# A selective-scan and feed-forward kernel: the first drive in halves, joint drives and more joint weighings on GpSimd, and a new order of the work

### Which function is being tuned?

```python
xn = layernorm(x)                                   # the outer norm
# the state-space branch, on xn
xh = layernorm(xn) * ln_g + ln_b                    # 512 x 256
xi, z = split(xh @ W_in)                            # 512 channels each
u = silu(causal_conv(xi, conv_w, 4 taps) + conv_b)
dt_lo, Bm, Cm = split(u @ W_xp)                     # 16, 16 states, 16 states
delta = softplus(dt_lo @ W_dt + dt_bias)
for t in range(512):                                # 512 channels x 16 states
    h = h * exp(delta[t] * A) + (delta[t] * u[t]) * Bm[t]
    y[t] = sum over states of h * Cm[t]
branch = ((y + u * D_skip) * silu(z)) @ W_out + xn
# the feed-forward branch, on xn, weights int32 / 127
ffn = (silu(xn @ Wg.T) * (xn @ Wu.T)) @ Wd.T
out = x + branch + ffn
```

### Which lines change?

- The first drive (step 0) is made in two halves, one for each state. The first half waits for the first spread row alone and goes ahead of the first half scan; the second half stands behind that half scan.
- In row 0 GpSimd convolves the second tile of channels instead of the first.
- Seven times, two drives of GpSimd in one tile are made by one instruction (DRIVE_JOINED marks the earlier one; it is made together with the next GpSimd drive, at that one's place).
- There are 27 joint weighings in place of 18, most of them of other steps.
- Four tiles have other kinds of steps; the number of GpSimd's drives stays 46.
- Every number of the four plans and of DRIVE_SPOTS is another; shown are a few lines of the first plan.

```diff
--- before.py
+++ after.py
@@ -35,161 +35,163 @@
...
-    ("STATS", 0): (None, None, -139.9, None), ("RSTD", 0): (None, None, None, -108.5),
...
-    ("SPREAD", 1): (-66.2, 2, None, None), ("SPREAD", 2): (-62.5, 2.2, None, None),
...
-    ("SPREAD", 3): (-47.6, 3.9, None, None), ("SOFT", 0): (None, -37.2, None, None),
...
-    ("XSILU", 1): (None, -51.7, None, None), ("XSILU", 2): (None, -47.5, None, None),
...
+    ("STATS", 0): (None, None, -155.9, None), ("RSTD", 0): (None, None, None, -80.9),
...
+    ("SPREAD", 0): (-73.3, 1.3, None, None), ("SPREAD", 1): (-64.7, 2.1, None, None),
...
@@ -241,22 +243,28 @@
 POOL, SBUF, PSUM = "psd"
 STEP_KINDS = [
     ["ddddddpd", "ddpdpddp", "pdpdppdp", "sdsdpdpd"],
-    ["pdpddspd", "dpddpddp", "ppddpddd", "ddpdpdpd"],
-    ["sdsdppdp", "dspdsdpd", "ppdpdsdp", "pdpdpdpd"],
-    ["dpsdpdsd", "pddpdpds", "dsdppdpd", "sdpdpdsd"],
+    ["pdpdsdsp", "dpddpddp", "pdpdpddd", "ddpdpdpd"],
+    ["sdsdppdp", "dpsdsdpd", "ppdpdsdp", "pdpdpdpd"],
+    ["sdpdpsds", "pddpdpds", "dsdppdpd", "sdpdpdsd"],
 ]
 DRIVE_SPOTS = [
-    [[-1, 0, 1.5, 2.5, 3, 4.5, 4, 6], [7, 8, 4.5, 10, 6.5, 12.5, 13.5, 11.5], [13.5, 15.5, 15, 18.5, 15, 17, 20, 17], [23, 23, 23.5, 25, 24, 28, 25.5, 29]],
-    [[-3, 0.5, -3, 2.5, 3.5, 4.5, 4, 5], [7, 5.5, 8, 10.5, 9.5, 11.5, 13, 12], [14, 15, 17.5, 18.5, 17.5, 19, 21, 22], [23.5, 24, 21.5, 26, 25, 28.5, 27, 30.5]],
-    [[-0.5, -0.5, 1.5, 1.5, -0.5, 1, 3, 3.5], [7.5, 8, 6.5, 9, 9, 11.5, 8, 13.5], [10, 14, 17, 15, 19.5, 19.5, 20, 17], [18.5, 23, 20.5, 26, 25.5, 28, 28, 30.5]],
-    [[-1, -4, 0.5, 1, 0, 3, 5.5, 5.5], [5.5, 7.5, 9.5, 6.5, 11, 7.5, 13.5, 13.5], [15, 15.5, 17, 15, 15.5, 20, 17, 22], [23, 23, 23, 26.5, 23.5, 28, 28, 30]],
+    [[-1, 0, 1.5, 2, 3.5, 4, 3.5, 6], [7, 8.5, 5.5, 10, 8, 12, 13, 10.5], [10.5, 16, 13.5, 17.5, 14, 16, 20.5, 17.5], [23, 23, 23.5, 26, 24, 28.5, 26.5, 30]],
+    [[-2.5, -0.5, -0.5, 1.5, 2, 4, 4.5, 3], [7, 6.5, 8.5, 10, 9, 11, 13, 11.5], [11.5, 16, 13, 18, 13, 20, 21.5, 22], [23.5, 24, 21, 25.5, 24.5, 28, 25, 29.5]],
+    [[-1, -1, 1, 1, -1, 0.5, 4, 2], [6.5, 6.5, 6.5, 9, 9.5, 11, 9.5, 13.5], [9.5, 13, 17, 15.5, 19, 20, 20.5, 16], [20.5, 23.5, 20.5, 26, 24.5, 28, 27.5, 30]],
+    [[-1, -0.5, -1.5, 1, -0.5, 4, 4, 5], [1.5, 7.5, 9.5, 5, 10.5, 9, 13, 13], [15.5, 15.5, 17, 15.5, 17.5, 19.5, 19.5, 22.5], [23.5, 23.5, 23.5, 26.5, 25, 28, 28.5, 30.5]],
 ]
-POOL_CONV = [(0, 0)]
+POOL_CONV = [(1, 0)]
 WEIGH_JOINED = [
-    ["....j..j", ".....j..", ".......j", "......j."],
-    ["j.....j.", "..j.j..j", ".j......", ".......j"],
-    ["...j..j.", "......j.", ".....j.j", "....j..j"],
-    ["........", "j.j.....", ".j......", ".j.j...."],
+    [".j....j.", ".j.j.j..", "..j.j...", "j.j....."],
+    ["j..j..j.", ".j......", "j..j..j.", ".j......"],
+    ["...j.j..", "j....j..", ".....j..", "j......."],
+    ["........", "j.j...j.", ".j......", "........"],
+]
+DRIVE_JOINED = [
+    ["........", "........", "j.......", "........"],
+    ["........", "........", "..j.....", "....j..."],
+    ["........", "........", "j.......", "j......."],
+    ["..j.....", "........", "...j....", "........"],
 ]
 
 
@@ -323,6 +331,16 @@
     joined[-2] = False
     for g in range(1, NB * STEPS):
         joined[g] = joined[g] and not joined[g - 1]
+
+
+    drive_marks = [mark for row in DRIVE_JOINED for tile in row for mark in tile]
+    with_earlier, taken_along = {}, set()
+    for g in range(NB * STEPS):
+        later = next((a for a in range(g + 1, g - g % PAIRS + PAIRS) if by_pool[a]), None)
+        if drive_marks[g] == "j" and by_pool[g] and g not in with_earlier and later is not None:
+            with_earlier[later] = g
+            taken_along.add(g)
+
 
 
     before_of, last_in = [], {True: -1, False: -1}
@@ -440,7 +458,7 @@
         decay_made, drive_made, pool_drive_made = sem("decay_made"), sem("drive_made"), sem("pool_drive_made")
         scanned, weighted, last_weighted, summed = sem("scanned"), sem("weighted"), sem("last_weighted"), sem("summed")
         gated, last_turned, last_copied = sem("gated"), sem("last_turned"), sem("last_copied")
-        first_decayed = sem("first_decayed")
+        first_decayed, first_b_filled, first_driven = sem("first_decayed"), sem("first_b_filled"), sem("first_driven")
         spilled, reloaded, stored = sem("spilled"), sem("reloaded"), sem("stored")
 
         x_v = x.rearrange("b (t p) d -> b p t d", p=P)
@@ -696,6 +714,8 @@
                         r = bc_row(pair) + 2 * part + j
                         last = pe.matmul((y_du if i == 1 else decay_p)[:, j, :], eye[:, r:r + 1].to_broadcast([P, P]),
                                          xp_rows[:, :], start=True, stop=True)
+                        if i == j == 0:
+                            last.then_inc(first_b_filled, 1)
                     last.then_inc(spread_filled, 1)
                 elif name == "WARM":
 
@@ -1093,10 +1113,15 @@
                 else:
                     for n_spare, fills in enumerate(spare_fills):
                         dve.wait_ge(drained[BANKS + n_spare], fills)
+                if g == 0:
+                    dve.wait_ge(du_made, 1)
+                    dve.wait_ge(first_b_filled, 1)
+                    nc.vector.tensor_tensor(drive[:, 0:1, :], du(0), decay_p[:, 0:1, :], ALU.mult).then_inc(first_driven, 1)
+                    return
                 if g < EARLY:
                     dve.wait_ge(du_made, 1)
                     dve.wait_ge(spread_filled, g + 1)
-                    du_from, b_from = du(0), (decay_p if g == 0 else y_du)[:, :, :]
+                    du_from, b_from = du(0), y_du[:, :, :]
                 else:
                     if tile == 0:
                         wait_bc(dve, b, pair, 0)
@@ -1112,7 +1137,9 @@
 
             def scan(b, s):
                 g = STEPS * b + s
-                if by_pool[g]:
+                if g == 0:
+                    dve.wait_ge(first_driven, 1)
+                elif by_pool[g]:
                     dve.wait_ge(pool_drive_made, pool_before[g] + 1)
                 else:
                     dve.wait_ge(drive_made, own_before[g] + 1)
@@ -1123,6 +1150,9 @@
                 if g == 0:
                     dve.wait_ge(first_decayed, 1)
                     nc.vector.tensor_tensor_scan(h[:, 0, 0, :], decayed[:, 0, :], driven[:, 0, :], 0.0, ALU.mult, ALU.add)
+                    dve.wait_ge(spread_filled, 1)
+                    nc.vector.tensor_tensor(drive[:, 1:2, :], du(0), decay_p[:, 1:2, :], ALU.mult).then_inc(drive_made, 1)
+                    dve.wait_ge(drive_made, 1)
                     dve.wait_ge(decay_made, 1)
                     nc.vector.tensor_tensor_scan(h[:, 0, 1, :], decayed[:, 1, :], driven[:, 1, :],
                                                  0.0, ALU.mult, ALU.add).then_inc(scanned, 1)
@@ -1232,18 +1262,24 @@
                 nc.gpsimd.tensor_tensor(hs, hs, BC[:, n + 1 - steps:n + 1, 2:2 + states, :], ALU.mult).then_inc(weighted, steps)
 
             def pool_drive(g):
+                if g in taken_along:
+                    return
                 b, s = divmod(g, STEPS)
                 tile, pair = divmod(s, PAIRS)
                 n, _ = bc_slot(b, pair)
+                first = with_earlier.get(g, g)
+                steps, apart = (1, 1) if first == g else (2, g - first)
                 if g >= H_RING:
                     pool.wait_ge(summed, g - H_RING + 1)
                 elif g == H_RING - 1:
                     pool.wait_ge(spilled, 16)
                 pool.wait_ge(du_made, CT * b + tile + 1)
                 if tile == 0:
-                    wait_bc(pool, b, pair, 0)
-                nc.gpsimd.tensor_tensor(h[:, g % H_RING, :, :], du(tile).to_broadcast([P, 2, L]),
-                                        BC[:, n, 0:2, :], ALU.mult).then_inc(pool_drive_made, 1)
+                    for with_pair in sorted({first % PAIRS, pair}):
+                        wait_bc(pool, b, with_pair, 0)
+                nc.gpsimd.tensor_tensor(h[:, first % H_RING:g % H_RING + 1:apart, :, :],
+                                        du(tile)[:, None, :, :].to_broadcast([P, steps, 2, L]),
+                                        BC[:, n - (g - first):n + 1:apart, 0:2, :], ALU.mult).then_inc(pool_drive_made, steps)
 
             nc.gpsimd.memset(W_t[:, :, :], 0.0).then_inc(step_weights_cleared, 1)
             nc.gpsimd.memset(power[:, :, :], -0.5).then_inc(power_made, 1)
```

More of the change, by code:

```diff
@@ L53 @@
[L53 to L63, removed]
@@ L75 @@
-    ("TAP", 5): (None, None, -36.9, None), ("TAP", 6): (None, None, -38, None), ("TAP", 7): (None, None, -33.6, None),
-    ("TAP", 8): (None, None, -29.5, None), ("TAP", 9): (None, None, -30, None),
-    ("TAP", 10): (None, None, -25.7, None), ("TAP", 11): (None, None, -21, None),
+    ("STATS", 0): (None, None, -155.9, None), ("RSTD", 0): (None, None, None, -80.9),
+    ("NORM", 0): (None, None, -52.2, None), ("XN", 0): (None, None, -127.7, None),
```

(101 more changed lines are left out.)

75 lines of the change are left out of this document (removed), and 93 rows, old and new, of tables (FIRST_PLAN, LAST_PLAN, SECOND_PLAN, THIRD_PLAN).

### Where does the old version spend its time?

One profiled execution on the slowest core, in us unless ns is written; L12 is line 12 of the kernel. 1 busy time (PEld: TensorE's weight loads), 2 busy tenths in 40 slices (PEclk: granted clock), 3 DMA queues, 4 the chain that ended last, 5 costly groups with the idle time before them and its releaser, 6 DMA issues.

```text
span 487.4 us, 6350 instructions; the slowest of 8 cores (483.5 to 487.4 us)
## 1 busy us (share of the span) xinstructions
PE 455.1 (93%) x2184; PEld 328.2 (67%) x2184; DVE 454.4 (93%) x362; ACT 371.2 (76%) x549; POOL 430.7 (88%) x185
## 2 busy tenths in 40 slices
PE   7989979999999998989799887999999999999997
PEld 6436756676568876576457755767657886667885
DVE  4668999899999999999999999999899999999994
ACT  3799998779996689599699687779898664675530
POOL 2307999999899999969899999999989999999991
PEclk9888886888888889999999999888888888888889
DMA  7768301001585511001398510100393902000001
GB/s 183 253 144 311 135 0 44 1 0 45 142 252 178 184 43 45 0 2 43 88 235 255 180 44 1 44 1 0 67 260 100 327 25 67 0 0 1 2 0 44
DMA packets 21120, 45.64 MB, mean 94 GB/s; under 512 B 1744, under 2 KB 11856, under 8 KB 21088
## 3 DMA queue, kind: packets, MB, share of 16 engines
q1 hardware_dynamic: 20800, 44.98, 31.1%
q10 hardware_dynamic: 288, 0.26, 0.2%
HBM read 39.99 MB, written 5.24 MB: 93 GB/s over the span
## 4 chain that ended last, share of the span: by engine, by line
PE 51%; DVE 14%; POOL 13%; issue 11%; ACT 9%; DMA 1%; DVEq 0%; SPq 0%; POOLq 0%; ACTq 0%
PE y_du L724 15%; PE general L583 12%; PE general L590 12%; POOL h L1232 9%; DVE h L1136 8%; POOL h L1245 3%; PE general L623 3%; PE general L612 3%; DVE drive L1106 3%; ACT L750 3%; PE general L636 2%; ACT decay L940 2%; ACT decay_p L940 2%; DVE CPRE L1023 1%; PE general L665 1%
## 5 line engine op out<-in xcount | busy, mean ns | idle before, releaser
L1232 POOL TENSOR_TENSOR h<-h,BC 128x1024 f32<-128x1024 f32 (+1 forms) x110 | 296.0, 2715 | 11.3 <-DVE h L1136 11.3
L724 PEld LDWEIGHTS y_du<-eye,h 128*128 128x128 f32 x1024 | 132.0, 153 | 38.9 <-issue 22.3
L724 PE MATMUL y_du<-eye,h 128*128 128x128 f32 x1024 | 147.7, 299 | 8.6 <-POOL h L1232 6.0
L1136 DVE TENSOR_TENSOR_SCAN h<-decay,drive 128x1024 f32<-128x1024 f32 x66 | 150.3, 2277 | 1.9 <-DVE drive L1106 0.6
L1136 DVE TENSOR_TENSOR_SCAN h<-decay_p,h 128x1024 f32<-128x1024 f32 x60 | 136.4, 2274 | 3.7 <-issue 2.0
L940 ACT ACTIVATE decay_p<-DELTA,negA 128x511 f32<-128x511 f32 x120 | 77.8, 680 | 33.3 <-DVE h L1136 32.9
L940 ACT ACTIVATE decay<-DELTA,negA 128x511 f32<-128x511 f32 x136 | 89.7, 711 | 0.7 <-DVE h L1136 0.6
L1106 DVE TENSOR_TENSOR drive<-y_du,BC 128x1024 f32<-128x1024 f32 x66 | 80.4, 1219 | 2.3 <-ACT y_du L890 1.5
L750 ACT ACT_TABLE_LOAD x50 | 64.2, 1283 | 2.5 <-PEq L1313 1.7
L1245 POOL TENSOR_TENSOR h<-YGT,BC 128x1024 f32<-128x1024 f32 x26 | 61.3, 2367 | 0.0
L583 PE MATMUL general<-XNT,W_u 128*128 128x512 f32 x96 | 52.1, 678 | 3.1 <-DVE HG L1039 3.0
(11 more groups left out here) (104 smaller groups left out, 447.8 us busy)
## 6 DMA issues: line engine op xcount, KB each, us to landing
BC<-rows_out SPq DMA_DIRECT2D x60, 512.0 KB, 7.5
XHT<-out SPq DMA_DIRECT2D x4, 512.0 KB, 3.8
out<-XHT SPq DMA_DIRECT2D x8, 256.0 KB, 2.2
CPRE<-x SPq DMA_DIRECT2D x3, 512.0 KB, 10.1
out<-CPRE SPq DMA_DIRECT2D x3, 512.0 KB, 2.9
W_in<-w_in SPq DMA_DIRECT2D x2, 512.0 KB, 9.4
rows_out<-xp_rows SPq DMA_DIRECT2D x8, 128.0 KB, 3.5
HG<-w_gate SPq DMA_DIRECT2D x1, 768.0 KB, 9.3
```

The costliest lines, as they stand in the source:

```text
L724: last = pe.matmul(yT[:, t * P:(t + 1) * P], h[:, (STEPS * b + s) % H_RING, j, t * P:(t + 1) * P], eye[:, :], is_transpose=True, start=(pa ...
L1136: nc.vector.tensor_tensor_scan(h[:, g % H_RING, :, :].rearrange("p a b -> p (a b)"), decayed.rearrange("p a b -> p (a b)"), driven.rearran ...
L1232: nc.gpsimd.tensor_tensor(hs, hs, BC[:, n + 1 - steps:n + 1, 2:2 + states, :], ALU.mult).then_inc(weighted, steps)
```

### How fast was the old version?

| what | value |
|---|---|
| time, median of 3 runs | 490.99 us (489.94 to 491.27) |
| span of the profiled execution, slowest core | 487.4 us |
| spans of the 8 cores | 483.5 to 487.4 us |
| mean granted TensorE clock, 8 cores | 0.866 to 0.929 |
| busy: TensorE matmul | 455.1 us (93%) |
| busy: VectorE | 454.4 us (93%) |
| busy: GpSimd | 430.7 us (88%) |
| busy: ScalarE | 371.2 us (76%) |

### What was expected?

VectorE was taken to set the pace from 100 to 400 us, with GpSimd and TensorE nearly full. Gains of 1.0 us at the start and 1.2 us from joining gave -2.2 us: 488.8 us, between 484.8 and 492.3 us.

### Faster or slower?

Change in run time: +1.1%.

The changed kernel takes 495.79 us (median of 4 runs, 493.95 to 497.52) against 490.73 us before (489.94 to 491.27): 1.0112 times as long, with a 95% interval of 1.0095 to 1.0129. It is slower by 5.1 us, where 2.2 us of gain were forecast. Every ratio here compares fast executions alone, as in some the cores of a die show a lower granted clock and take some per cent longer. The profiled execution is the slowest of the four, 497.52 us.

A forecast was written before the change was run, and what follows sets the result against it.

The forecast's parts named there:

- the price of holding two results back: GpSimd's joint weighings: one of two steps takes 4542 ns against 2370 ns for one step, so each saves 198 ns.
- The danger: Joint weighings hand over their first step 2.2 us later; a quarter of sixteen delays stopping TensorE or VectorE gives about 497 us.
- The start: First drive in halves, awaiting only the first state's row: up to 1.6 us sooner, counted as 1.0 us because of ScalarE's decay.
- the second half is only moved: At the start, the first drive's second half merely goes behind the first scan's half; no cost was counted.
- GpSimd's relief: Nine more joint weighings and seven joint drives free 3.2 us of GpSimd; 1.2 us of it reaches the end.
- The new places: Moved places of all other work across the kernel: counted as 0, with a spread of 2 us.

### Why was the prediction wrong?

**The main cause.** The forecast was 488.8 us, 2.2 us faster; measured were 495.79 against 490.73 us, a ratio of 1.0112. Of that, 0.8% hangs on one of the joint weighings. GpSimd weighed (multiplied by C) steps 57 and 58 of row 1's last tile in one instruction, so the place in the ring of B and C that step 57 still held was given back at 251.3 us instead of 240.8 (core 5). The loads of row 2, whose first step is 64, bunched behind it: seven of 512 KB went out within 5.8 us instead of 12.8, which asks for about 630 GB/s where the core's DMA engines at full share moved 332, and row 2's sixteen loads took a median of 11.6 us to land where they took 7.0. GpSimd's first drive of row 2 stood up to 5.2 us for one of them. On core 5, where it stood 4.74 us, VectorE lost about as much in two waits. GpSimd's product of delta and u for the next tile came late, ScalarE's copy of it waited 4.11 us, the decay behind the copy came late, and a scan stood 2.75 us. And TensorE stood 1.39 and 2.67 us for two weighings, its granted clock fell to 0.57 for the next 4 us, and a product of row 1 came so late that VectorE stood 2.20 us. The eight scan steps there took 30.6 us in place of 26.2 on the median core. With those two steps weighed singly, all else of the change in place, the loads landed in time, the stretch took 26.6 us and the kernel 491.93 us against 490.31, a ratio of 1.0032.

**What the load alone does not explain.** The same joint weighing put into the kernel before delayed the load in the same way (GpSimd waited 2.5 to 3.2 us on five cores) and cost only 0.18%, between nothing and 0.38%. And with the changed kernel's drives moved so that GpSimd never waited for the load, the stretch took 26.9 us on the four cores with a TensorE clock of 1.00 there, about 28 on two with 0.87 to 0.88, and 31 on two with 0.81. In the changed kernel's profiled execution cores 0 and 1, which end last, had 0.81 in that stretch as well and took 30.9 and 32.7 us: core 0 lost no more than the cores at 0.81 did without any wait for the load. That execution took 497.52 us; it and the one of 497.08 us have cores 0 and 1 at mean clocks of 0.841 to 0.848, while in the two others, 493.95 and 494.51 us, no core is under 0.858. With steps 57 and 58 single, no core is under 0.853 in any of ten runs. So the loss is the late load together with an order of work that has little slack there and a lower TensorE clock on some cores, and the runs do not part the three. The kernel before had a clock of 1.00 in that stretch on all cores. Why one pair of cores gets 0.81 there and the others do not stays open.

**The step that failed first: the price of holding two results back.** The prediction counted a joint weighing as 198 ns saved on GpSimd, and saw as its danger that the first of the two steps is handed over 2.2 us later to TensorE or VectorE. By the mean durations the saving was nearly right (2 x 2364 less 4545 is 183 ns; a joint drive saves 2 x 2366 less 4539, 193 ns, with 2366 ns as the mean of its single drives). The Trainium skill ("GPSIMD Engine Reference", section 3.1) gives 4497 ns for a `tensor_tensor` add of 2048 float32 elements on GpSimd; the trace agrees, with 4545 and 4539 ns for a product. The danger was looked for at the wrong consumer. A weighing does not only feed TensorE; its count also frees the place into which SyncE loads the next row, and SyncE issues its loads in one order, so those behind the first bunch up. Against the start of scan 64 the release came not 2.2 but 6.4 us later (13.0 us ahead of it on core 5, 19.4 before), since a joint drive and the end of scan 58 now came first. The load that GpSimd then stood for, B of row 2's fifth pair of states, was itself issued no later than before (7.2 us ahead of scan 64, 6.6 before); it landed 5.2 us later because it queued behind the bunch. The prediction's price for its own danger, 492 to 497 us from a tenth to a quarter of sixteen small delays, holds the measured time, but by luck: one joint weighing of the sixteen joint instructions made 3.9 us of it, by another way.

**DMA was left out of the sum.** The profile before showed a DMA share of 0.33 to 0.37 in the three middle stretches, and it was passed over as far from full. In the burst of row 2's loads the share is 1.00 (268 to 276 us), and what comes is 332 GB/s on core 5 and 361 on core 1. The Trainium skill ("DMA: Bandwidth & Descriptors", section Bandwidth) puts what each of two cores that stream from one HBM domain gets at about 358 GB/s; the 332 and 361 measured here agree with it roughly, though no run here shows what sets the limit.

**The start.** 1.0 us was counted for the first drive in halves, out of at most 1.6 us (the two halves, 1.06 and 0.62 us, are 1.7). The first scan did begin sooner (0.5 to 0.6 us on the median core), limited by ScalarE's first decay as the prediction said it could be. But the halves alone, in the kernel before, made it slower by 0.16% (0.06 to 0.26%): the second half ends 1.1 us later than the whole drive did, ScalarE's copy of the spread B waits 1.39 us for it, and scan 2 begins 1.0 us later. The step that failed is "the second half is only moved": it is what ScalarE waits for. In the whole change scan 2 begins 1.4 us sooner all the same. There the new order puts the copy of du, at 35.72 us, ahead of ScalarE's third copy of spread rows (before, it came behind, at 37.83 us), which is the likely reason.

**GpSimd's relief.** 3.2 us less work was forecast; the slowest core has 429.9 us busy in place of 430.7. Two terms were mis-sized. The sum took the durations of single records, but in a full queue the record of the next instruction begins about 0.05 us before that of the last one ends: from start to start a single weighing or drive takes 2.32 us and a joint one 4.49 (means of the two traces), so joining saves 0.14 us and sixteen joints 2.3 us. And the change moves the first product of delta and u, which the list of changes does not name, from VectorE (0.69 us) to GpSimd, where such products take 1.28 us each. Whether GpSimd's time counts at all is not settled: without the joint drives, beside steps 57 and 58 single, the ratio was 1.0065 (1.0040 to 1.0090) against 1.0032 (1.0016 to 1.0047) with them, but on another chip and with a lower TensorE clock in the stretch where row 2 begins.

**The new places.** They were counted as 0 with a spread of 2 us. With steps 57 and 58 single, 1.6 us of loss remain (0.16 to 0.47%), and the scans are 1.9 us late at step 32, 1.1 at step 56 and 3.2 at step 64, before row 2 begins. All four traces of the new order agree on one part: steps 16 to 32 take about 3 us longer than before, and steps 32 to 48 about 2 us less. Smaller shifts are not to be read from one execution: steps 8 to 16 took 1.6 us longer in the kernel before with only the joint weighing of steps 57 and 58 added, which that edit does not reach. No run tells which of the moved stages the rest of the loss comes from.

### What carries over to other kernels?

Before two results are made or handed over in one instruction, list everybody who counts the first of them, the issuer of loads that waits for a buffer to come free above all: loads issued in one order bunch behind one late release, and a load issued no later than before can then land late. A mean DMA share of a third says nothing of a burst; compare the bytes that may be issued in the burst's time with the GB/s of the fullest stretch. And when an instruction is cut in two, see which half the others wait for: the sooner half gains only what its own consumer can use, and the later half may be the one on the path.

### What did the runs show of the hardware that was not expected?

- A short stand of TensorE cost more than itself: on core 5 it was busy 1.33 of 4 us, and in the next 4 us it had 0.57 of its clock while its queue was full. The 24 products that followed took 7.03 us, where 12 of the same took 2.75 us at 1.00.
- Cores of one chip that run the same program had different clocks in the same stretch, in pairs: with GpSimd never waiting for the load, 0.81 on cores 0 and 1, 0.86 to 0.87 on cores 2 and 3, and 1.00 on the other four. The stretch of eight scan steps there took 31.0 us at 0.81 against 26.9 us at 1.00.
